# A decoder layer kernel with PSUM banks named for each product, a Gelu read twice, and new orders of work on every engine

## The diff under test

PSUM becomes one array of eight banks. A table gives each product of TensorE its own bank, or its first of two, and a product waits for the readers of those units that last held the banks it takes. The attention outputs also have banks from that table. The projections of the self attention for two batches lie in one bank instead of two.

The normed row after cross attention is not made. xn_scale writes its scaled row over x2, turned into the feed-forward's input, and the feed-forward's sum is formed in that scale: the hidden scale gets a factor xback (tt, hrt), and the epsilon of the last layer norm is scaled by its square (eps2).

The hi part of the hidden layer, h_hi, is a second Gelu read from PSUM, where it was a copy of the first one's result. The warm-up has six products. Seven of the eight h_lo units go from VectorE to GpSimd; some copies (k_hi.0, ctx_hi, attn copies, x1T_copy.1, qx_hi.0, xnT_hi, cross_oT.2) go from ScalarE to VectorE. The context's row maxima have a buffer for each batch. xT is loaded in one piece, it and wk_s by ScalarE's queue, and w_up earlier. The lists of all engines are in a new order.

The diff, cut: of the lists only parts are shown, and the many functions whose only change is the name of a bank or of a semaphore are left out.

```diff
 SPLIT_WEIGHTS = ["wk_c", "wv_c"]
-WARM_UP = 16
+WARM_UP = 6
 QUANT_PARTS = 4
...
 ACT_TABLE = """
-ident_half.0 w_hi.wk_c q_hi.0 ctx_hi.0 q_hi.1 k_hi.0 kx_hi.0 kx_32.0 k_hi.1 v_copy.1 v_copy.0 w_hi.wv_c ctx_hi.1
-vc_copy.0 kx_hi.1 kx_32.1 vc_copy.1 self_exp.0.0 self_exp.0.1 self_exp.1.0 self_attn_copy.0 ctx_hi.2 self_exp.1.1
-self_attn_copy.1 self_oT.0 kx_hi.2 wsign.0 vc_copy.2 wabs.0 x1T_copy.0 self_exp.2.0 self_exp.2.1 qx_32.0 self_exp.3.0
-qx_hi.0 self_attn_copy.2 self_oT.1 self_exp.3.1 ctx_hi.3 kx_32.2 self_attn_copy.3 self_oT.2 x1T_copy.1 qx_32.1 wsign.1
-qx_hi.1 wabs.1 kx_hi.3 self_oT.3 kx_32.3 cross_exp.0.0 cross_exp.0.1 x1T_copy.2 cross_exp.0.2 qx_32.2 qx_hi.2
-x1T_copy.3 cross_exp.0.3 qx_32.3 qx_hi.3 cross_exp.0.4 cross_exp.0.5 vc_copy.3 cross_attn_copy.0 cross_exp.1.0
-cross_exp.1.1 cross_exp.1.2 cross_exp.1.3 cross_oT.0 cross_exp.1.4 cross_exp.1.5 cross_attn_copy.1 cross_exp.2.0
-cross_exp.2.1 cross_exp.2.2 cross_oT.1 cross_exp.2.3 cross_exp.2.4 cross_exp.2.5 cross_attn_copy.2 cross_exp.3.0
-cross_exp.3.1 cross_exp.3.2 cross_exp.3.3 xnT_hi.1 cross_exp.3.4 cross_exp.3.5 cross_oT.2 gelu.1.0 cross_attn_copy.3
-xnT_hi.0 h_hi.1.0 gelu.1.1 h_hi.1.1 gelu.0.1 h_hi.0.1 cross_oT.3 gelu.0.0 h_hi.0.0 xnT_hi.2 gelu.2.1 xnT_hi.3 h_hi.2.1
-gelu.2.0 h_hi.2.0 gelu.3.0 h_hi.3.0 gelu.3.1 h_hi.3.1
+load.wk_s load.xT ident_half w_hi.wk_c q_hi.0 q_hi.1 ctx_hi.0 v_copy.0 w_hi.wv_c kx_hi.1 kx_32.1 kx_hi.0 kx_32.0
+v_copy.1 wsign.0 wabs.0 vc_copy.0 vc_copy.1 self_exp.0.0 self_exp.0.1 self_attn_copy.0 ctx_hi.3 self_exp.1.0 kx_hi.2
+kx_32.2 self_exp.1.1 wsign.1 self_oT.0 kx_32.3 wabs.1 kx_hi.3 self_oT.1 self_exp.2.0 vc_copy.2 x1T_copy.0 self_exp.2.1
+self_exp.3.0 qx_32.0 self_exp.3.1 self_oT.2 qx_32.1 qx_hi.1 self_oT.3 x1T_copy.2 qx_32.2 qx_hi.2 cross_exp.0.0
+cross_exp.0.1 cross_exp.0.2 cross_exp.0.3 cross_exp.0.4 x1T_copy.3 cross_exp.0.5 qx_32.3 qx_hi.3 vc_copy.3
+cross_exp.1.0 cross_exp.1.1 cross_exp.1.2 cross_exp.1.3 cross_exp.1.4 cross_exp.1.5 cross_oT.0 cross_exp.2.0
+cross_attn_copy.1 cross_exp.2.1 cross_exp.2.2 cross_oT.1 cross_exp.2.3 cross_exp.2.4 cross_exp.2.5 cross_exp.3.0
+cross_exp.3.1 cross_exp.3.2 xnT_hi.0 cross_exp.3.4 cross_exp.3.3 h_hi.0.0 gelu.0.0 cross_exp.3.5 gelu.0.1 h_hi.0.1
+h_hi.1.0 cross_oT.3 gelu.1.0 h_hi.1.1 xnT_hi.2 gelu.1.1 gelu.2.0 gelu.2.1 h_hi.2.0 h_hi.2.1 gelu.3.0 h_hi.3.0 gelu.3.1
+h_hi.3.1
 """
...
+cmax_red.2.1 cmax_red.2.7 cmax_red.2.0 crow_hi.2 cross_recip.0 cross_o_norm.0 crow_lo.2 cmax_red.3.1 cmax_red.3.4
+crow_copy.2 cmax_red.3.2 cmax_red.3.3 cmax_red.3.6 cmax_red.3.0 cmax_red.3.7 cmax_red.3.5 cross_recip.1 cross_o_norm.1
+crow_hi.3 crow_lo.3 cross_resid.0 cross_stats.0 crow_copy.3 cross_aggr.0 cross_veps.0 x2_base.2 cross_resid.1 den.0
+deninv.0 cross_stats.1 cross_aggr.1 cross_veps.1 xn_scale.0 den.1 deninv.1 xn_scale.1 tern.1.1 xnT_lo.0
+cross_attn_copy.2 cross_recip.2 cross_o_norm.2 xnT_hi.1 xnT_lo.1 tt.0 cross_oT.2 cross_attn_copy.3 tt.1 cross_resid.2
+cross_recip.3 cross_stats.2 cross_o_norm.3 cross_aggr.2 cross_veps.2 den.2 eps2.0 deninv.2 xn_scale.2 cross_resid.3
+cross_stats.3 xnT_lo.2 cross_aggr.3 gdiag.0 cross_veps.3 den.3 deninv.3 hden.0 xn_scale.3 hr.0 xnT_hi.3 xnT_lo.3 hrt.0
+gdiag.1 ffn_resid.0 hden.1 ffn_stats.0 hr.1 ffn_aggr.0 hrt.1 ffn_veps.0 eps2.1 ffn_resid.1 tt.2 tt.3 ffn_stats.1
+eps2.3 gdiag.2 ffn_norm.0 eps2.2 h_lo.3.1 ffn_aggr.1 hden.2 ffn_veps.1 hr.2 hrt.2 ffn_resid.2 gdiag.3 ffn_norm.1
+ffn_stats.2 hden.3 ffn_aggr.2 hr.3 hrt.3 ffn_resid.3 ffn_veps.2 ffn_stats.3 ffn_aggr.3 ffn_veps.3 ffn_norm.2
+ffn_norm.3
...
 POOL_TABLE = """
-vc_ones.2 stack_ones.2 stack_ones.3 vc_ones.0 stack_ones.1 stack_ones.0 vc_ones.1 init_ident.0 ctx_lo.0 kx_lo.0
-ctx_lo.1 kx_lo.1 ctx_lo.2 self_pow.0 x2_base.0 qx_lo.0 ctx_lo.3 self_pow.1 kx_lo.2 x2_base.1 self_pow.2 qx_lo.1
-x2_base.2 kx_lo.3 self_pow.3 x2_base.3 qx_lo.2 qx_lo.3 cross_pow.0 cross_pow.1 cross_pow.2 hroot.1 cross_pow.3 hroot.0
-ffn_pow.1 ffn_pow.0 hroot.2 hroot.3 ffn_pow.2 ffn_pow.3
+stack_ones.2 stack_ones.0 init_ident ctx_lo.1 vc_ones.1 vc_ones.0 stack_ones.1 kx_lo.0 kx_lo.1 vc_ones.2 self_pow.0
+stack_ones.3 self_pow.1 qx_lo.0 x2_base.0 qx_lo.1 self_pow.2 qx_lo.2 kx_lo.3 x2_base.1 self_pow.3 qx_lo.3 cross_pow.0
+cross_pow.1 h_lo.0.0 h_lo.0.1 x2_base.3 cross_pow.2 h_lo.1.0 h_lo.1.1 cross_pow.3 hroot.0 h_lo.2.0 hroot.1 h_lo.2.1
+ffn_pow.0 h_lo.3.0 hroot.2 ffn_pow.1 hroot.3 ffn_pow.2 ffn_pow.3
 """
...
 SP_TABLE = """
-load.wq_s load.mask load.xT0 load.wk_c load.bk load.xT1 load.bq load.ctx0 load.wk_s mask_dma.1 mask_dma.2 mask_dma.0
-q_stack.0.0 q_stack.0.1 q_stack.0.2 load.wv_s q_stack.1.0 q_stack.1.1 q_stack.1.2 k_stack.0.0 k_stack.0.1 k_stack.0.2
-load.wv_c k_cstack.0.0 k_stack.1.0 load.ctx1 k_cstack.0.1 load.bv load.bo k_cstack.0.2 load.wo_c k_stack.1.1
-k_stack.1.2 load.x load.wq_c load.wo_s srow_dma.0 k_cstack.1.0 k_cstack.1.1 load.ctx2 k_cstack.1.2 load.w_up
-srow_dma.1 k_cstack.2.0 k_cstack.2.1 load.ctx3 q_cstack.0.0 q_cstack.0.1 q_cstack.0.2 load.w_down k_cstack.2.2
-q_cstack.1.0 q_cstack.1.1 q_cstack.1.2 crow_dma.0 q_cstack.2.0 q_cstack.2.1 q_cstack.2.2 q_cstack.3.0 q_cstack.3.1
-crow_dma.1 k_cstack.3.0 k_cstack.3.1 k_cstack.3.2 q_cstack.3.2 mask_dma.3 crow_dma.2 crow_dma.3 store.1 store.0
-store.2 store.3
+load.mask load.wq_s load.wk_c load.ctx1 load.wv_s load.bk load.ctx0 load.wv_c k_stack.0.0 k_stack.0.1 q_stack.0.0
+q_stack.0.1 k_stack.0.2 q_stack.0.2 load.w_up q_stack.1.1 q_stack.1.0 k_stack.1.0 q_stack.1.2 k_stack.1.2 k_stack.1.1
+load.ctx2 mask_dma.0 load.bq k_cstack.0.0 srow_dma.0 load.ctx3 load.bv k_cstack.0.1 load.w_down load.wo_c mask_dma.1
+load.wo_s k_cstack.1.1 load.x k_cstack.1.0 load.bo k_cstack.0.2 srow_dma.1 load.wq_c q_cstack.0.0 q_cstack.0.1
+q_cstack.0.2 k_cstack.2.0 k_cstack.2.1 k_cstack.1.2 q_cstack.1.2 k_cstack.2.2 q_cstack.1.1 q_cstack.1.0 crow_dma.0
+q_cstack.2.0 mask_dma.2 q_cstack.2.1 q_cstack.2.2 k_cstack.3.2 mask_dma.3 k_cstack.3.1 k_cstack.3.0 q_cstack.3.0
+crow_dma.1 q_cstack.3.1 q_cstack.3.2 crow_dma.2 crow_dma.3 store.1 store.0 store.2 store.3
 """
-SLOTS = ("0120120120102102102021021212120121212021212121212121212102102101201201202102102102102102102102102102"
-         "10")
-
+BANKS = ("5431024027204302704720472026741027303742756414710427042704240721023402402460242047204072407240724062"
+         "07420247024720562014214040247021042320527430123457231701")
...
-TAIL = [u for u in PE_ORDER if u[0] in TAIL_STEPS]
+ORDERS = {"pe": PE_ORDER, "act": ACT_ORDER, "dve": DVE_ORDER, "pool": POOL_ORDER}
+ENGINE_OF = {unit: engine for engine, order in ORDERS.items() for unit in order if unit[0] != "load"}
+
+
+def joins_bank(unit):
+
+    return unit[0] in ("self_values", "cross_values") and unit[2] > 0
+
+
+OPENERS = [u for u in PE_ORDER if not joins_bank(u)]
+BANK = {unit: int(s) for unit, s in zip(OPENERS, BANKS)}
 SCORES = [u for u in PE_ORDER if u[0] in ("self_scores", "cross_scores")]
-ATTENTIONS = [(u[0].split("_")[0], u[1]) for u in SCORES if u[2] == 0]
+ATTENTIONS = [(step, b) for step in ("self", "cross") for b in range(BATCH)]
+
+
+def banks_of(unit):
+
+    return range(BANK[unit], BANK[unit] + (2 if unit[0] in TWO_BANKS else 1))
+
+
+def readers_of(unit):
+
+    step, b, k = unit
+    readers = {"ones": [], "q_self": ["q_lo"], "k_self": ["k_lo"], "v_self": ["v_copy"], "k_ctx": ["kx_hi", "kx_32"],
+               "v_ctx": ["vc_copy"], "self_max": ["smax_red"], "cross_max": ["cmax_red"], "self_scores": ["self_exp"],
+               "cross_scores": ["cross_exp"], "self_values": ["self_attn_copy"], "cross_values": ["cross_attn_copy"],
+               "up": ["gelu", "h_hi"], "gram": ["gdiag"], "down": ["ffn_resid"], "any_keys": ["query_table"],
+               "w_sum": ["w_thr"], "bias_out": ["bias_copy"], "self_max_row": ["srow_copy"], "cross_max_row": ["crow_copy"],
+               "self_turn": ["self_o_norm"], "cross_turn": ["cross_o_norm"], "self_norm_turn": ["self_oT"],
+               "cross_norm_turn": ["cross_oT"], "self_out": ["self_resid"], "cross_out": ["cross_resid"],
+               "x1_turn": ["x1T_copy"], "q_cross": ["qx_32"], "ffn_in": ["xnT_lo"]}
+    return [(reader, b, k) for reader in readers[step]]
...
+        psum = stack.enter_context(nc.psum_tensor("psum", [128, 8, 512], F32))
...
+        def after(step, b=0, k=0):
+            engine = ENGINE_OF[(step, b, k)]
+            return done[(engine, step)], nth(ORDERS[engine], step, b, k)
+
+        def bank(step, b=0, k=0):
+            return psum[:, BANK[(step, b, k)], :]
+
+        def pair(step, b=0, k=0):
+            return psum[:, BANK[(step, b, k)]:BANK[(step, b, k)] + 2, :]
...
+        def attn_of(step, b):
+            return bank(f"{step}_values", b).rearrange("p (g n) -> p g n", g=GROUPS)
...
+            def h_lo(b, i):
+                pool.wait_ge(*after("gelu", b, i))
+                pool.wait_ge(*after("h_hi", b, i))
+                pool.tensor_tensor(h_parts[b][:, ff_half(i), 1, :], hid[b % 2 * 2 + i][:], h_parts[b][:, ff_half(i), 0, :], ALU.subtract)\
```

(124 more changed lines are left out.)

831 lines of the change are left out of this document (437 added, 394 removed).

## What the kernel has to compute

```python
x = _layernorm(x + _L0_attn_ref(x, Wq, Wk, Wv, Wo))                      # x: 32 x 100 x 256
x = _layernorm(x + _L0_xattn_ref(x, ctx, ctx, mask, ...))                # ctx: 32 x 361 x 256, biases on q, k, v, o
x = _layernorm(x + _L0_ffn_ref(x, w_up, w_down))

def _ternary_linear(x, w):
    alpha = mean(abs(w))
    w_t = sign(w) * (abs(w) > 0.5 * alpha)
    rms = sqrt(sum(x * x, -1)) / sqrt(d)
    return einsum('bsd,fd->bsf', x / (rms + 1e-8), w_t)
def _L0_ffn_ref(x, w_up, w_down):                                        # 256 -> 1024 -> 256
    h = gelu(_ternary_linear(x, w_up), approximate=False)
    return _ternary_linear(h, w_down)
```

## Where the time went without the edit

| | |
|---|---|
| time, median of 3 runs | 143.87 us (143.85 to 144.74) |
| span of the profiled execution, slowest core | 141.6 us |
| spans of the 8 cores | 135.0 to 141.6 us |
| mean granted clock, slowest core (core 2) | 0.886 |
| mean granted clock, the other cores | 0.909 to 0.961 |
| busy of 141.6 us: TensorE, VectorE, ScalarE, GpSimd | 118.2, 90.1, 73.5, 38.1 us |

### One profiled run, no edit

The page is one execution under the profiler, slowest core; times in us unless marked ns, Lnnn a source line. Parts: engine busy times, 40 slices in busy tenths (PEclk is TensorE's granted clock), DMA queues, the critical chain, the costliest instruction groups (busy, mean ns, idle before and its releaser), DMA issues.

```text
span 141.6 us, 3718 instructions; the slowest of 8 cores (135.0 to 141.6 us)
## 1 busy us (share of the span) xinstructions
PE 118.2 (83%) x1464; PEld 88.3 (62%) x1464; DVE 90.1 (64%) x218; ACT 73.5 (52%) x129; POOL 38.1 (27%) x45
## 2 busy tenths in 40 slices
PE   0999995797899959558999697997999899998950
PEld 0997773575575757223766475454567687998940
DVE  6718619706610603946596998679996616979781
ACT  3025532444862988700494668327568898606400
POOL 8944040404040301551054075000001101132331
PEclk9999998699857977965589999559999999999997
DMA  2862567868730410560010001420000000001102
GB/s 78 190 186 87 164 213 182 221 181 263 269 126 5 139 73 14 130 255 2 0 29 17 5 0 47 133 73 0 6 0 6 5 5 0 2 5 29 31 5 58
DMA packets 9555, 11.44 MB, mean 81 GB/s; under 512 B 3170, under 2 KB 7746, under 8 KB 9282
## 3 DMA queue, kind: packets, MB, share of 16 engines
q1 hardware_dynamic: 9538, 11.20, 27.0%
HBM read 6.63 MB, written 0.41 MB: 50 GB/s over the span
## 4 chain that ended last, share of the span: by engine, by line
PE 46%; DVE 25%; DMA 8%; ACT 6%; issue 5%; SPq 4%; POOL 3%; POOLq 0%; DVEq 0%; ACTq 0%
PE slot L872 19%; DVE nmax_c L672 9%; PE tail L872 6%; PE attn L983 5%; DMA qst_c<-qx_parts 5%; PE slot L1096 4%; PE slot L939 4%; DMA bv_sb<-in_bv 3%; SPq L343 3%; PE tail L1007 3%; PE tail L1012 3%; DVE qst_c L617 2%; POOL x L430 2%; DVE nmax_s L666 1%; ACT w_sign L558 1%
## 5 line engine op out<-in xcount | busy, mean ns | idle before, releaser
L672 DVE TENSOR_REDUCE nmax_c<-slot 100x2 f32<-100x722 f32 x32 | 28.0, 902 | 6.4 <-PE slot L939 6.3
L514 ACT ACTIVATE prob<-slot 128x800 f32<-128x800 f32 (+2 forms) x32 | 25.7, 841 | 10.4 <-PE slot L967 7.7
L939 PE MATMUL slot<-kst_c,qst_c 64*100 64x361 f16 x64 | 12.0, 420 | 3.1 <-DMA qst_c<-qx_parts 2.7
L983 PE MATMUL attn<-prob,v_c 128*32 128x100 f32 (+1 forms) x384 | 12.3, 267 | 0.0
L666 DVE TENSOR_REDUCE nmax_s<-slot 100x8 f32<-100x800 f32 x8 | 7.5, 984 | 6.7 <-PE slot L930 6.7
L435 POOL TENSOR_TENSOR power_cross<-veps_cross,exponents 100x2 f32<-100x2 f32 x4 | 2.8, 699 | 32.1 <-DVE veps_cross L759 32.1
L414 POOL TENSOR_TENSOR ctx_parts<-ctx_sb,ctx_parts 128x722 f16<-128x722 f32 x4 | 6.4, 1597 | 18.1 <-ACT ctx_parts L475 18.1
L872 PE MATMUL slot<-wv_c_parts,ctx_parts 128*128 128x256 f16 (+1 forms) x72 | 10.2, 305 | 1.2 <-DVE nmax_s L666 1.2
L983 PEld LDWEIGHTS attn<-prob,v_c 128*32 128x32 f32 (+1 forms) x384 | 8.6, 114 | 2.3 <-issue 1.8
L967 PE MATMUL slot<-qst_c,kst_c 64*128 64x100 f16 (+1 forms) x192 | 8.2, 212 | 2.2 <-DVE nmax_c L672 1.8
L872 PE MATMUL slot<-ctx_parts,wk_c_parts 128*128 128x361 f16 x48 | 9.8, 362 | 0.3 <-POOL ctx_parts L414 0.3
(11 more groups left out here) (132 smaller groups left out, 241.2 us busy)
## 6 DMA issues: line engine op xcount, KB each, us to landing
kst_c<-kx_parts SPq DMA_DIRECT2D x12, 180.5 KB
ctx_sb<-in_ctxT SPq DMA_DIRECT2D x4, 361.0 KB, 4.6
w_raw<-in_w_up SPq DMA_DIRECT2D x1, 1024.0 KB, 7.4
w_raw<-in_w_down SPq DMA_DIRECT2D x1, 1024.0 KB, 6.7
arena<-q_parts SPq DMA_DIRECT2D x6, 100.0 KB, 2.0
arena<-k_parts SPq DMA_DIRECT2D x6, 100.0 KB, 2.4
qst_c<-qx_parts SPq DMA_DIRECT2D x12, 50.0 KB, 1.8
xT_sb<-in_xT SPq DMA_DIRECT2D x2, 200.0 KB, 4.3
```

Source lines behind the costliest of these rows:

```text
L514: act.activation(prob[n % PRING][0:keys, :, :], product(f"{step}_scores", b, u)[0:keys, :, 0:QUAD * TOK], ACT.Exp)\
L672: dve.tensor_reduce(nmax_c[b % 2][:, :, j], product("cross_max", b, j)[0:TOK, :, 0:CTX], AX.X, ALU.max, negate=True)\
L939: last = pe.matmul(dst[0:TOK, e, 0:CTX], qst_c[b][of_side(e), j * TOK:(j + 1) * TOK], kst_c[b % KBUFS][of_side(e), j * CTX:(j + 1) * CTX], ...
L983: last = pe.matmul(attn[rows, quad, 0:TOK], v_of(8 * half + 2 * quad + e), prob[n % PRING][0:keys, e, m * TOK:(m + 1) * TOK], start=first ...
```

## A guess before measuring

The prediction took the kernel as bound mostly by TensorE, busy 118.2 of 141.6 us, with gaps for small products' one bank. Terms 2.5 + 1.5 + 1 + 0.5 - 0.2 - 0.8 = 4.5 us: 143.87 to 139.4 us, range 135.5 to 143.6.

## Measured

New time over old: 0.917, so faster.

The kernel after took 132.53 us, median of 4 runs (130.93 to 137.15), beside 143.86 us for the kernel before (142.46 to 144.74). In some executions the cores of one die show a lower granted clock and take longer; these are in the medians, but not in the ratio, which is 0.917 (95% interval 0.903 to 0.931). The profiled run took 131.96 us.

The account below looks back on a forecast made before the run.

Parts of the forecast that it names:

- The stage ahead of the self scores: From the head to 50 us, before the first self scores: the forecast's sum had no term here.
- The term for gaps between 50 and 70 us: Where self attention gives way to cross attention: own banks and earlier w_up work remove about 2.5 us of TensorE gaps.
- The term for slots freed between 70 and 110 us: Around 80 to 90 us, VectorE 89% busy: 0.5 us gained, mostly from slots freed, despite copies from ScalarE.
- The term for the head: At the start: six warm-up products, about 2.0 us instead of 5.34, let the first projection start earlier; 1 us gained.
- The term for the clock: From 60 to 70 us: a filled TensorE gets more than its 0.58 granted clock; 1.5 us gained.
- The small terms: Two costs: 0.8 us for GpSimd's slower h_lo and some 0.2 us for hrt at the end.
- The rival: VectorE's added middle copies and the head's lower clock cost more than banks free: 146 us; slower by over 1%, chance 0.15.

## Looking back

### Why the forecast had the sign right and the size wrong

**The main cause.** The kernel is 11.3 us faster (143.86 to 132.53 us) since small products and attention outputs no longer share a bank or two, and new orders on every engine use that room; in the runs made, neither brought a gain without the other. With every new order kept and the banks shared (three slots of two banks for large products, two banks for the rest), the kernel took 143.5 to 146.7 us, median 146.4, beside 140.3 to 146.3 us, median 144.6, for the kernel before on the same chip. With every new order kept, small products and attention outputs confined to two banks, and large ones placed anew in the other six, it took 141.1 us, beside 132.75 us for the changed kernel on the same chip, 8.4 us more. With the old orders and named banks it took 151.1 us, and with the old orders, the old banks and the new arithmetic 142.9 to 152.3 us. So the gain is one of banks and orders together. Each of these rests on one table of banks, and another table could give another size.

**Where the time went.** In the median core TensorE's last product comes 9.1 us earlier: 2.0 us of that up to the self maxima, 4.8 us from there to the first self scores, 0.4 us from there to the first cross scores, 1.2 us in the cross scores, and 0.7 us behind them. Its idle time up to the last product fell from 18.6 to 13.6 us. The other 2.4 us of the slowest core's 11.4 are its own lag behind the median core, which was 5.1 us before and is 2.7 us after in the profiled runs. What each part of the change gives can be read by stage, from two kernels with the new orders (shared banks; small products confined). The stage ahead of the self scores took 10.4 and 9.4 us in them, 14.1 before and 9.3 after, and 13.5 with named banks in the old orders: so it is mostly the orders' gain. From the first self scores to the first cross scores they took 42.3 and 43.1 us, 39.0 before and 38.6 after; in the cross scores 38.3 and 38.6 us, 34.6 before and 33.4 after, with 68 more products than before. There the new orders alone gain nothing: TensorE idled 4.4 and 4.0 us in the cross scores, against 4.2 before and 0.4 after, as the values' product waited 1.3 and 1.1 us with shared banks (core 1) until VectorE had read a small product in its bank. Free banks take these waits away. The Trainium skill, "PSUM — Partial Sum Buffer", section "Summary: rules for kernel authors", advises that a matmul target another bank than the one being read, with semaphores set by bank; these two kernels show what it cost here to have few banks for that.

**The stage ahead of the self scores, counted with nothing: this step failed, and it is the largest.** The forecast's sum has no term between the head and 50 us. There VectorE had waited 8.0 us (core 1) for products of self maxima that stood behind context projections in TensorE's list, and now waits 2.8 us. TensorE's own idle time in the stage fell from 4.0 to 1.1 us in the median core, which is 2.9 of the 4.8 us gained. The other 1.9 us go with work put off: 20 fewer products stand ahead of the first self scores, four of the output bias (1.1 us before) and 16 of self maxima. The forecast named the new lists of all engines, but gave them no term of their own.

**The term for gaps between 50 and 70 us, 2.5 us: this step failed too.** The forecast took the gaps it could see in the old order, where x1T, the query projection and the output projection came out of one bank, and expected 2.5 us of them back. The wait of 1.5 us for the copy of x1T did go. But the stretch from the first self scores to the first cross scores took 39.0 us before (35.6 to 74.6) and 38.6 us after (28.8 to 67.4): 0.4 us gained, with 16 more products in it. From 50 to 70 us TensorE idled 4.8 us before and 5.2 us after, in the slowest core of each, and 4.5 and 4.7 us in the median core; waits for the query rows remain, 1.65 us the longest in that core, with waits of up to 0.75 us for VectorE's row maxima. What sets the length of this stretch now is open. VectorE's busy time in these 20 us rose from 13.7 to 17.4 us in the median core, but with seven of its quantising operations put behind the first cross maxima TensorE idled no longer there (6.9 against 6.8 us from the first self scores to the first cross scores), and the time rose by only 0.8 us, on another chip. The banks did count here: with the new orders and fewer banks the same stretch took 42.3 and 43.1 us. They paid for the new orders, and not for a gain over the old kernel.

**The term for slots freed between 70 and 110 us, 0.5 us: mis-sized.** Cross attention's scores lost 3.8 us of TensorE's idle time (4.2 to 0.4 us), of which 1.2 us show as a shorter stage and the rest as 68 more products done in it. The forecast had looked at VectorE's busy share (89% from 80 to 90 us) and called the stage bound by it. VectorE is still busy 91% of those 10 us after, and TensorE yet idles 0.2 us instead of 1.3: both engines were near the top at once, so a VectorE 89% busy did not bound the stage. Here and ahead of the self scores the forecast's error was to price only waits that the old order showed, and to give a new order made for more banks no term of its own.

**The term for the head, 1 us: the sign was right, the cause wrong.** The forecast took its 1 us from a shorter warm-up. The self maxima begin 2.0 us earlier (21.5 to 19.5 us), and the time owes nothing to the warm-up: with sixteen products instead of six the kernel took 131.67 us beside 132.75, and the self maxima began at 19.6 us instead of 19.4 in the median core. In one more pair, on another chip, they began at 19.5 us with sixteen and at 18.0 us with six, and that kernel, with seven later operations of VectorE moved, took 133.35 us beside 131.98. Some of the head's gain comes with any warm-up: its products start at 2.73 us instead of 3.81, as the ones are ready earlier. The rest lies among the changed loads and lists and was not taken apart. The six products also took 2.9 us, and not the 2.0 us forecast. The forecast had named the reason, a lower clock, and counted it too small. In core 7 the first eight products of a projection took 3.01 us behind six warm-up products and 1.0 us of idle time, and 1.52 us behind sixteen without a gap, so that the second projection began at 9.50 and at 9.37 us. The granted clock reads 1.00 in both stretches; the durations show the lower rate. By the Trainium skill, "TensorE: Matmul & The Clock Gate", section "What's actually happening", the slow state is the default and activity releases it; the trace agrees by these two durations.

**The term for the clock, 1.5 us: read from a row that was not typical, and its size stays open.** The forecast took 7.8 busy us at a granted clock of 0.58, from 60 to 70 us. That was the slowest core alone; six of the other seven had 1.00 there. After the change all eight cores have 0.50 to 0.83 from 60 to 70 us, so in that stretch most of them lost clock. Over the whole span the slowest core's mean granted clock rose from 0.886 to 0.960, but the median of the cores only from 0.950 to 0.953, while its span fell from 136.5 to 127.5 us: these 9.0 us owe the clock next to nothing. The profiled run of the kernel before was a good one in this, though. In four runs of it on another chip the median core had 0.909 to 0.947, at spans of 136.5 to 138.9 us, and in four of the changed kernel beside them 0.944 to 0.963. Among the first four, the three at 0.909 to 0.924 had spans 0.8 to 2.4 us longer than the one at 0.947; from that a clock higher by 0.03 may be worth 1 to 2 us, an estimate that no run settles.

**The small terms.** GpSimd's hidden lo parts were counted with a cost of 0.8 us. They took 947 ns each instead of 572 ns on VectorE:

```profile
L805 DVE TENSOR_TENSOR arena<-hid,arena 128x400 f16<-128x400 f32 x8 | 4.6, 572 | 0.8 <-ACT arena L575 0.5
```

```profile
L481 POOL TENSOR_TENSOR arena<-hid,arena 128x400 f16<-128x400 f32 x7 | 6.6, 947 | 12.0 <-ACT hid L617 7.2 <-ACT arena L622 4.8
```

TensorE's idle time from the last cross scores to its last product did rise by 0.8 us, from 0.7 to 1.5 us, but that the number fits is luck. Its longest wait there is for an exponential, and none is for a lo part (core 7, from 100 to 123 us):

```profile
PE psum L1154 <- ACT prob L553: 1.0, 1, 1.0
PE psum L1183 <- DVE x L931: 0.4, 1, 0.4
PE psum L1183 <- ACT hid L617: 0.2, 1, 0.2
```

With small products confined to two banks and the same lo parts on GpSimd it was 0.8 us. The 0.2 us for the extra operation at the end can't be seen: from the last product to the end of the span it is 5.2 us in both kernels. Leaving out the normed row and reading Gelu twice bring nothing that could be measured: with old orders and old banks the new arithmetic ran between 142.9 and 152.3 us, beside 144.6.

**The rival.** More copies on VectorE and a lower clock at the head were to cost more than the banks free, for 146 us. VectorE's busy time did rise, from 90.1 to 94.1 us, and the head's low rate did come. But neither kept the kernel from 132.5 us, so that rival is ruled out for the time as a whole.

**What stays open.** Why named banks in the old order were slower than the kernel before (151.1 against 144.9 us) isn't settled: the low clock covered twelve of forty slices, but one table of banks can't say whether the order or the table is at fault. Open too are what paces TensorE between the first self scores and the first cross scores, and how much of the 8.4 us belongs to the small products alone, as large ones had been placed anew with them.

### What to carry to other kernels

A list of work that was made under few PSUM banks hides the price of those banks: look at what the list could be with more of them, since the waits that can be seen in the old list are only the rest. Take shared banks and orders as one change, and to learn what the banks give, change their table alone under the new lists, where reordering by hand to fit old banks moved transfers as well. Compare then stage by stage: here the new orders gained in one stage and, without the banks, gave it back in the next two. And look at a row in more than the slowest core before building a term on it. Keep the issue of a small row on the critical chain ahead of bulk loads in its queue.
